# A last stage of attention-like operations on zeros, behind the experts

## The chip, the cores and the metric

The program runs on one core of one Trainium2 chip. The metric is the device time of the whole program in microseconds (us). The engines are named as in the profile: PE (TensorE; PEld its weight loads), DVE (VectorE), ACT (ScalarE), POOL (GpSimd), SP (SyncE, which issues most transfers). SBUF and PSUM are the on-chip memories; matmuls write to PSUM.

## The reference, cut to what matters

One layer on 32 sequences of 64 rows and 256 features, with a context of 1601 rows per sequence:

```python
x = x + xattn(layernorm(x), ctx, ctx)     # 16 heads of 16
x = x + circuit_block(layernorm(x))       # cumprod of cosines, a feed-forward of 1024, two norms
x = x + experts(layernorm(x))             # 1 shared and 7 routed experts, top 2, hidden width 704
return x
```

Everything that is returned is computed by the kernel before. The change adds nothing to it.

## The kernel before, in words

`build` calls two functions one after the other. `attention_and_circuit` holds cross attention and the circuit block, `experts` the routed feed-forward. [...]

In attention, for each batch and each pair of heads, PE multiplies a block-diagonal query with the stacked keys into four PSUM banks (`scores`, L952, 96 rows of the array, 402 columns, fp32r), DVE scales the scores and takes their minimum in one instruction with an accumulator (`take_scores`, L636), ACT takes the exponent with a sum (L459), PE turns the probabilities in pieces of 128 x 128 (`turn`, L963, fp32 transposes), ACT copies them out of PSUM (L453), and `weigh` (L983) multiplies them with the values: fp32 matmuls whose weights are 32 columns wide, four of them side by side at PSUM partitions 0, 32, 64 and 96. Keys and values of the next batch are projected in between by `three` (L915 to L917, fp32r in three products). [...]

The circuit block follows in the same nc.Block, in an order that is written out for each engine (`DVE_ORDER`, `ACT_ORDER`, `PE_ORDER`, `POOL_ORDER`).

In the experts, 30 blocks of 256 tokens go through gate and up (L1657 to L1659 into `e_psg`), Silu on ACT (L1593), the split into high and low parts on ACT and DVE (L1603, L1403) and down (`e_psy`). POOL splits the down weights (L1327, L1330) and issues the indirect transfers (L1340, L1347); it has nothing to do in the last blocks. At the end DVE combines (`combine`, L1412), adds the last shared block (L1566), and SP stores the output in four pieces and waits for them:

```python
for q in range(NG):
    sp.wait_ge(combined, GT * (q + 1))
    sp.wait_ge(y_added, GT * (q + 1) // BJ)
    sp.dma_start(out[...], acc[...]).then_inc(stored, 16)      # L1313
sp.wait_ge(stored, 16 * NG)
```

That wait is the last thing in the program. `build` and `kernel` below are as they were before the change:

Of the kernel before, what the change touches and what calls it, by code (L numbers as in the profile page):

```python
# [6 lines left out]
F32 = mybir.dt.float32  # L7
F32R = mybir.dt.float32r
ALU = mybir.AluOpType
ACT = mybir.ActivationFunctionType  # L10
AX = mybir.AxisListType

P = 128
# [1744 lines left out]
                body(it)  # L1758


def build(nc, ins, out):

    def scratch(name, shape):
        return nc.dram_tensor(name, shape, F32, kind="Internal").ap()

    q_scr, x1_scr = scratch("q_scr", [2, D, TOK]), scratch("x1_scr", [NT - 1, P, D])
    rows_scr, ys_scr = scratch("rows_scr", [PLACES, D]), scratch("ys_scr", [PLACES + SLOTS * P, D])
    with nc.semaphore("out_stored") as out_stored, nc.sbuf_tensor("x1_mv", [P, NT, 2], F32) as x1_mv, nc.sbuf_tensor("x1_by", [P, 2, NT], F32) as x1_by, \
         nc.sbuf_tensor("x1_rs", [P, NT], F32) as x1_rs, nc.sbuf_tensor("x1_ex", [P, NT], F32) as x1_ex:
        kept = attention_and_circuit(nc, ins["ctxT"], ins["x"], q_scr, ins["wq"], ins["bq"], ins["wk"], ins["bk"], ins["wv"], ins["bv"], ins["wp"],  # L1770
                              ins["rows"], ins["ident"], x1_scr, x1_mv, x1_by, x1_rs, x1_ex, ins["w1"], ins["b1"], ins["w2"], ins["wr"], ins["rb"],
                              rows_scr, ins["wgu"], ins["wd"], ins["tri"], ins["counts"])
        experts(nc, out_stored, rows_scr, ys_scr, ins["wgu"], ins["wd"], *kept, out)


# [48 lines left out]
```

## Time and profile before

| what | value |
|---|---|
| time, median of 2 runs | 1943.74 us (1943.71 to 1943.76) |
| span of the profiled execution, first to last instruction | 1941.7 us |
| PE busy | 1876.6 us, 97% |
| DVE busy | 1468.1 us, 76% |
| ACT busy | 1136.1 us, 59% |
| POOL busy | 652.9 us, 34% |
| mean granted TensorE clock | 0.988 |

The span runs from the first to the last instruction on the core; the time of a run holds 2.0 us more (1943.74 - 1941.7) that lie around it. Busy shares are an average over stages: attention runs up to about 1435 us, the circuit block to about 1537 us, the experts to the end.

### The profile page before, as it was taken

To read this page: it belongs to the slowest core of one execution; us is meant where nothing else is said; L and a number is where in the kernel's file an instruction comes from. 1 tells how busy PE (TensorE), PEld (TensorE's weight loads), DVE (VectorE), ACT (ScalarE), POOL (GpSimd) and SP (SyncE) were. 2 spreads that over 40 slices of the span, in tenths; PEclk is the share of its full clock that TensorE was granted. 3 is DMA by queue.
4 is the path that set the end of the run, shared out by engine and by line. 5 is a ranking of instruction groups with operands and counts; after the bars stand their busy time and mean duration, and the time that the engine had idled before them with its cause. 6 is when DMAs were issued, how large, how long until landed. Compare 5 with 4: busy or idle time off the path is not lost. (4 is left out here: it accounts for less than half of the span.)

```text
span 1941.7 us, 46658 instructions
## 1 busy us (share of the span) xinstructions
PE 1876.6 (97%) x18832; PEld 1777.8 (92%) x18832; DVE 1468.1 (76%) x2796; ACT 1136.1 (59%) x1921; POOL 652.9 (34%) x643
## 2 busy tenths in 40 slices
PE   7899999999999999999999999999879889999998
PEld 5899999999999999999999999999867789999998
DVE  6777778777777777777777778777788567766667
ACT  2465666666566656666665566656765436665552
POOL 3222223322222323222223232223031126888860
PEclk9899999999999999999999999999989799999999
DMA  8666666666666666666666666667510236666633
GB/s 272 170 155 162 156 174 169 164 157 159 161 153 167 170 167 167 157 158 157 159 167 164 170 165 162 156 163 189 149 60 23 76 118 209 225 220 218 229 115 132
DMA packets 146790, 313.85 MB, mean 162 GB/s; under 512 B 57888, under 2 KB 77216, under 8 KB 143120
## 3 DMA queue, kind: packets, MB, share of 16 engines
q1 hardware_dynamic: 140672, 295.03, 56.2%
q0 software_dynamic: 4752, 13.38, 2.3%
q8 instruction: 149, 2.44, 0.5%
q10 hardware_dynamic: 1152, 2.47, 0.5%
q14 instruction: 65, 0.53, 0.1%
HBM read 134.20 MB, written 18.35 MB: 79 GB/s over the span
## 5 line engine op out<-in xcount | busy, mean ns | idle before, releaser
L453 ACT COPY a_pT<-a_pst 128x512 f32<-128x512 f32 x768 | 421.2, 583 | 409.0 <-PE a_pst L963 409.0
L459 ACT ACTIVATE a_probs<-a_probs,a_nmax 128x1601 f32<-128x1601 f32 x256 | 418.8, 1636 | 140.0 <-DVE a_probs L636 139.8
L636 DVE TENSOR_SCALAR_CACHE_REDUCE a_probs<-a_pss 128x1608 f32<-128x1608 f32 x256 | 467.3, 1825 | 12.8 <-PE a_pss L952 12.3
L963 PE MATMUL a_pst<-a_id,a_probs 128*128 128x128 f32 (+1 forms) x3328 | 452.6, 275 | 13.7 <-ACT a_pT L453 11.5
L963 PEld LDWEIGHTS a_pst<-a_id,a_probs 128*128 128x128 f32 (+1 forms) x3328 | 382.8, 141 | 51.1 <-issue 21.0
L355 POOL TENSOR_TENSOR a_tick<-a_tick 128x1 f32<-128x1 f32 x62 | 12.0, 193 | 953.4 <-DMA a_raw<-in_ctxT 892.1
L654 DVE TENSOR_SCALAR a_khi<-a_psk,a_bk 128x402 fp32r<-128x402 f32 x250 | 158.5, 634 | 142.9 <-PE a_psk L917 141.3
L360 POOL TENSOR_TENSOR a_clo<-a_raw,a_chi 128x402 fp32r<-128x402 f32 x240 | 247.0, 1060 | 4.8
L952 PE MATMUL a_pss<-a_kst,a_bd 96*128 96x402 f32 x1024 | 240.7, 357 | 6.4 <-DVE a_v L661 5.6
L915 PE MATMUL a_pso<-a_whi,a_chi 128*128 128x256 f32 (+1 forms) x806 | 241.9, 300 | 0.0
L917 PE MATMUL a_pso<-a_whi,a_clo 128*128 128x256 f32 (+1 forms) x806 | 227.2, 282 | 0.0
L916 PE MATMUL a_pso<-a_wlo,a_chi 128*128 128x256 f32 (+1 forms) x806 | 227.1, 282 | 0.0
L952 PEld LDWEIGHTS a_pss<-a_kst,a_bd 96*128 96x128 f32 x1024 | 184.3, 190 | 20.0 <-issue 12.5
L983 PE MATMUL a_pso<-a_pT,a_v 128*32 128x128 f32 x6656 | 196.9, 275 | 0.0
L1657 PE MATMUL e_psg<-e_xh,e_guh 128*128 128x256 f32 x660 | 189.7, 287 | 5.3 <-DVE e_hl L1403 3.8
L915 PE MATMUL a_psk<-a_chi,a_whi 128*128 128x402 f32 x500 | 194.2, 388 | 0.0
L983 PEld LDWEIGHTS a_pso<-a_pT,a_v 128*32 128x32 f32 x6656 | 179.4, 111 | 12.8 <-issue 12.5
L1658 PE MATMUL e_psg<-e_xl,e_guh 128*128 128x256 f32 x660 | 186.8, 283 | 0.0
L1659 PE MATMUL e_psg<-e_xh,e_gul 128*128 128x256 f32 x660 | 186.6, 283 | 0.0
L916 PE MATMUL a_psk<-a_clo,a_whi 128*128 128x402 f32 x500 | 173.4, 347 | 0.0
L917 PE MATMUL a_psk<-a_chi,a_wlo 128*128 128x402 f32 x500 | 173.3, 347 | 0.0
L656 DVE SCALAR_TENSOR_TENSOR a_klo<-a_psk,a_bk,a_khi 128x402 fp32r<-128x402 f32 x250 | 159.0, 636 | 9.0
(251 smaller groups left out, 3511.7 us busy)
## 6 DMA issues: line engine op xcount, KB each, us to landing
a_kst<-a_khi SPq DMA_DIRECT2D x1008, 100.5 KB, 2.6
a_kst<-a_klo SPq DMA_DIRECT2D x504, 100.5 KB, 2.6
a_raw<-in_ctxT SPq DMA_DIRECT2D x60, 804.0 KB, 5.5
f_gur<-in_wgu SPq DMA_DIRECT2D x24, 1408.0 KB, 6.2
f_dr<-in_wd SPq DMA_DIRECT2D x24, 768.0 KB, 7.2
a_bd<-q_scr SPq DMA_DIRECT2D x192, 32.0 KB, 2.0
e_big<-ys_scr SPq DMA_DIRECT2D x8, 512.0 KB, 6.7
a_pT<-in_ctxT SPq DMA_DIRECT2D x2, 1608.0 KB, 9.3
```

Source lines behind the costliest of these rows:

```text
L360: last = nc.gpsimd.tensor_tensor(out=c_lo[:, s, k, cols], in0=src[:, cols], in1=c_hi[:, s, k, cols].bitcast(F32), op=ALU.subtract)
L453: nc.scalar.copy(pT[:, p % HALF, 4 * i:4 * i + 4, :], ps_t[:, i % 2, :].rearrange("p (t q) -> p t q", q=P)).then_inc(t_copied_act, 1)
L459: nc.scalar.activation(pr, pr, ACT.Exp, bias=nmax[:, b, p:p + 1], scale=-1.0, accum_out=esum[:, b, p:p + 1]).then_inc(probs_ready, 1)
L636: nc.vector.tensor_scalar(probs[:, p % 2, :].rearrange("p (b k) -> p b k", b=QK), ps_s[:, :, 0:KQ], -SCALE, None, ALU.mult, ALU.min, accum ...
L915: nc.tensor.matmul(out, a[0], b[0], start=start, stop=False)
L916: nc.tensor.matmul(out, a[0], b[1], start=False, stop=False)
L917: return nc.tensor.matmul(out, a[1], b[0], start=False, stop=stop)
L952: mm = nc.tensor.matmul(ps_s[:, q, 0:KQ], bd[:, b, p, :], k_st[:, p, q * KQ:(q + 1) * KQ], start=True, stop=True)
L963: mm = nc.tensor.transpose(ps_t[0:r, i % 2, (t % 4) * P:(t % 4 + 1) * P], probs[:, p % 2, t * P:t * P + r], a_id_sb[:])
L983: mm = nc.tensor.matmul(ps_o[32 * j:32 * j + 32, 0:P], v_sb[0:r, b, t, 32 * p:32 * p + 32], pT[0:r, j, t, :], start=(t == 0), stop=(t == K ...
L1657: nc.tensor.matmul(out, a[0], b[0], start=start, stop=False)
L1658: nc.tensor.matmul(out, a[0], b[1], start=False, stop=False)
```

## The change

A third function, `shapes`, is called behind `experts`, in a block of its own. It allocates buffers of its own in SBUF and all eight PSUM banks, sets its inputs to zero on POOL, loads the identity, and runs other shapes of attention's operations on them. W is 416. Nothing of it is stored.

```diff
+def shapes(nc, identity):
...
+        @block.gpsimd
+        def _(pool):
+            for z in (a[:], b[:], kf[:], qf[:], kr[:].bitcast(F32), qr[:].bitcast(F32), zero[:]):
+                nc.gpsimd.memset(z, 0.0).then_inc(ready, 1)
+            pool.wait_ge(ready, 7)
+            nc.gpsimd.tensor_tensor(out=small[0:32, 0:16], in0=a[0:32, 0, 0:16], in1=a[0:32, 0, 16:32], op=ALU.add).then_inc(ready, 1)
+            nc.gpsimd.tensor_tensor(out=e[:, 0], in0=a[:, 0], in1=a[:, 1], op=ALU.add).then_inc(ready, 1)
+            nc.gpsimd.tensor_copy(e[:, 1], a[:, 1]).then_inc(ready, 1)
+
+        @block.tensor
+        def _(pe):
+            pe.wait_ge(ready, 7)
+            pe.wait_ge(loaded, 16)
+            for r in range(2):
+                for g in range(4):
+                    for j in range(4):
+                        nc.tensor.matmul(bank[32 * g:32 * g + 32, j, 0:W], qf[32 * j:32 * j + 32, 32 * g:32 * g + 32], kf[32 * j:32 * j + 32, :], start=True, stop=True)
+            nc.tensor.matmul(bank[:, 7, 0:W], qr[:], kr[:], start=True, stop=True)
+            for r in range(2):
+                for j in range(4):
+                    nc.tensor.matmul(bank[:, j, 0:W], qf[32 * j:32 * j + 32, :], kf[32 * j:32 * j + 32, :], start=True, stop=True)
+            nc.tensor.matmul(bank[:, 7, 0:W], qr[:], kr[:], start=True, stop=True)
+            for r in range(4):
+                for j in range(4):
+                    nc.tensor.matmul(bank[:, j, 0:W], qr[32 * j:32 * j + 32, :], kr[32 * j:32 * j + 32, :], start=True, stop=True)
+            nc.tensor.matmul(bank[:, 7, 0:W], qr[:], kr[:], start=True, stop=True)
+            for r in range(4):
+                for j in range(2):
+                    nc.tensor.matmul(bank[:, j, 0:W], qr[64 * j:64 * j + 64, :], kr[64 * j:64 * j + 64, :], start=True, stop=True)
+            nc.tensor.matmul(bank[:, 7, 0:W], qr[:], kr[:], start=True, stop=True)
+            for r in range(2):
+                for g in range(2):
+                    for j in range(4):
+                        nc.tensor.matmul(bank[64 * g:64 * g + 64, j, 0:W], qf[32 * j:32 * j + 32, 64 * g:64 * g + 64], kf[32 * j:32 * j + 32, :], start=True, stop=True)
+            nc.tensor.matmul(bank[:, 7, 0:W], qr[:], kr[:], start=True, stop=True).then_inc(tiled, 1)
+            for r in range(8):
+                nc.tensor.matmul(bank[:, 5, 0:P], qr[0:96, :], kr[0:96, 0:P], start=True, stop=True)
+            for r in range(8):
+                nc.tensor.transpose(bank[:, 6, 0:P], kf[:, 0:P], ident[:])
+            for r in range(8):
+                mm = nc.tensor.transpose(bank[:, 6, 0:P], kf[:, 0:P], ident[:])
+                mm = nc.tensor.matmul(bank[:, 7, 0:W], qr[:], kr[:], start=True, stop=True)
+            mm.then_inc(tiled, 1)
+
+        @block.vector
+        def _(dve):
+            dve.wait_ge(tiled, 2)
+            nc.vector.tensor_reduce(mx[:], bank[:, 0:4, 0:W], AX.X, ALU.max).then_inc(reduced, 1)
+            for u in range(4):
+                nc.vector.tensor_scalar(c[:, u], bank[:, u, 0:W], -1.0, None, ALU.mult, ALU.min, accum_out=mn[:, u:u + 1]).then_inc(reduced, 1)
+            dve.wait_ge(reduced, 5)
+            nc.vector.transpose(d[:].rearrange("p u k -> p (u k)"), a[:].rearrange("p u k -> p (u k)")).then_inc(reduced, 1)
+            dve.wait_ge(reduced, 6)
+            nc.vector.transpose(d[:, 0], bank[:, 0, 0:W]).then_inc(reduced, 1)
+            dve.wait_ge(reduced, 7)
+            nc.vector.tensor_reduce(mx[:], a[:], AX.X, ALU.max).then_inc(reduced, 1)
+            nc.vector.tensor_scalar(d[:], a[:], -1.0, None, ALU.mult, ALU.min, accum_out=mn[:, 4:5]).then_inc(reduced, 1)
+            dve.wait_ge(reduced, 9)
+            nc.vector.tensor_copy(mn[0:32, 5:6], mn[32:64, 4:5]).then_inc(reduced, 1)
+            nc.vector.tensor_copy(d[:], a[:]).then_inc(reduced, 1)
+
+        @block.scalar
+        def _(act):
+            act.wait_ge(ready, 7)
+            act.wait_ge(tiled, 2)
+            act.wait_ge(reduced, 9)
+            for u in range(4):
+                nc.scalar.activation(b[:, u], bank[:, u, 0:W], ACT.Exp, bias=zero[:], scale=-1.0, accum_out=sums[:, u:u + 1]).then_inc(raised, 1)
+            act.wait_ge(raised, 4)
+            for u in range(2):
+                nc.scalar.activation(b[:, u], bank[:, u, 0:W], ACT.Exp, bias=zero[:], scale=-1.0).then_inc(raised, 1)
+            act.wait_ge(raised, 6)
+            nc.scalar.copy(e[:, 2:4], bank[:, 2:4, 0:W]).then_inc(raised, 1)
+            act.wait_ge(raised, 7)
+            nc.scalar.activation(b[:], a[:], ACT.Exp, scale=-1.0).then_inc(raised, 1)
+
+        @block.sync
+        def _(sp):
+            sp.dma_start(ident[:], identity).then_inc(loaded, 16)
+            sp.wait_ge(raised, 8)
+            sp.wait_ge(reduced, 11)
+            sp.wait_ge(ready, 10)
...
         experts(nc, out_stored, rows_scr, ys_scr, ins["wgu"], ins["wd"], *kept, out)
+        shapes(nc, ins["ident"])
```

## Rows read from the trace of the kernel before

**Rows 1.** Timeline, POOL's last instruction and the end: start us, length us, engine, operation.
```profile
1888.37 0.96 POOL L1347 DMA_INDIRECT ys_scr<-e_yb,e_yat  x1 [0.30 <-issue]
...
1933.44 0.28 PE L1717 MATMUL e_psy<-e_dh,e_hh 128*128 128x256 f32 x1
1937.73 0.69 DVE L1566 TENSOR_TENSOR f_x<-e_psy,f_x 128x512 f32<-128x512 f32 x1
1938.49 0.37 SPq L1313 DMA_DIRECT2D out<-f_x  x1
```
**Rows 2.** Timeline where the attention block ends and the experts' block begins.
```profile
1536.67 0.27 DVE L908 TENSOR_TENSOR f_logits<-f_psl,f_rb 128x112 f32<-128x112 f32 x1 [4.88 <-PE f_psl L1171]
1537.24 0.10 POOL L1333 MEMSET e_tick<- 128x1 f32 x1 [5.64 <-POOLq L91]
```
**Rows 3.** Timeline of POOL: memsets of the circuit block.
```profile
1420.28 0.55 POOL L428 MEMSET f_c<- 128x256 f32 x1 [20.81 <-PE a_pss L952]
1420.68 1.00 POOL L429 MEMSET f_w<- 128x1024 f32 x1
1421.63 0.31 POOL L430 MEMSET f_qhd<- 128x256 f32 x1
```
**Rows 4.** Transfers: the identity's load; count, KB of one, median us from issue to landing.
```profile
f_id<-in_ident SPq DMA_DIRECT2D x1, 64.0 KB, 3.9
```
**Rows 5.** Timeline of PE: tiled values matmuls, transposes, fp32r products of 402 columns.
```profile
1002.80 3.05 PE L983 MATMUL a_pso<-a_pT,a_v 128*32 128x128 f32 x104
1006.62 1.04 PE L963 MATMUL a_pst<-a_id,a_probs 128*128 128x128 f32 x8
1009.65 0.35 PE L916 MATMUL a_psk<-a_clo,a_whi 128*128 128x402 f32 x1
1009.84 0.34 PE L917 MATMUL a_psk<-a_chi,a_wlo 128*128 128x402 f32 x1
```
**Rows 6.** L983 by source: what PE idled for before it (us, times).
```profile
  issue: 12.5, 64
```
**Rows 7.** Timeline of PE: fp32 matmuls of 512 columns, first after the start, then later.
```profile
12.20 5.80 PE L1012 MATMUL a_pss<-q_xT,a_raw 128*128 128x512 f32 x8 [0.68 <-ACT q_xT L467]
24.32 7.11 PE L1012 MATMUL a_pss<-q_xT,a_raw 128*128 128x512 f32 x16
```
**Rows 8.** Stretches: window, length, busy us (records) of PE, PEld, DVE, ACT, POOL, PEclk, DMA.
```profile
1546.00:1548.00 2.00, 2.00 (x11) 2.00 (x11) 1.83 (x7) 0.38 (x1) 0.18 (x1) 0.50 0.00 0
1548.00:1552.00 4.00, 4.00 (x32) 4.00 (x32) 3.24 (x8) 1.99 (x5) 3.92 (x4) 0.87 0.00 0
```
**Rows 9.** DVE groups by shape: count, busy us, mean ns of one, idle before.
```profile
L636 DVE TENSOR_SCALAR_CACHE_REDUCE a_probs<-a_pss 128x1608 f32<-128x1608 f32 x256 | 467.3, 1825 | 12.8 <-PE a_pss L952 12.3
L636 DVE DVE_READ_ACCUMULATOR a_probs<-a_pss 128x1 f32 x256 | 21.1, 82 | 0.0
L741 DVE TENSOR_SCALAR f_t<-f_u 128x512 f32<-128x512 f32 x8 | 3.3, 417 | 0.0
L864 DVE TENSOR_TENSOR_SCAN f_t<-f_c,f_hd 128x1024 f32<-128x1024 f32 x2 | 4.6, 2284 | 0.0
L1432 DVE TENSOR_REDUCE e_ty<-f_logits 128x16 f32<-128x112 f32 x1 | 0.3, 270 | 0.3 <-PEq L91 0.3
```
**Rows 10.** ACT groups by shape.
```profile
L459 ACT ACTIVATE a_probs<-a_probs,a_nmax 128x1601 f32<-128x1601 f32 x256 | 418.8, 1636 | 140.0 <-DVE a_probs L636 139.8
L459 ACT ACTIVATION_READ_ACCUMULATOR a_probs<-a_probs,a_nmax 128x1 f32 x256 | 47.7, 186 | 0.0
L616 ACT ACTIVATE f_hT<-f_psh,f_b 128x256 f32<-128x256 f32 x32 | 14.0, 470 | 11.5 <-PE f_psh L1141 10.2
L616 ACT ACTIVATE f_hT<-f_psh,f_b 128x512 f32<-128x512 f32 x16 | 10.2, 684 | 7.9 <-PE f_psh L1141 7.7
```
**Rows 11.** Timeline of ACT: the load of Silu's table and the first Silu.
```profile
1543.59 1.28 ACT L1593 ACT_TABLE_LOAD   x1
1546.22 0.38 ACT L1593 ACTIVATE e_sg<-e_psg 128x256 f32<-128x256 f32 x1 [1.35 <-PE e_psg L1659]
```

More of the change, by code:

```diff
@@ L1758, in _ @@
                 body(it)
+def shapes(nc, identity):
+    with ExitStack() as ctx:
+        sb = lambda n, s, d=F32: ctx.enter_context(nc.sbuf_tensor(n, s, d))
+        sem = lambda n: ctx.enter_context(nc.semaphore(n))
+        W = 416
+        a, b, c = sb("s_a", [P, 4, W]), sb("s_b", [P, 4, W]), sb("s_c", [P, 4, W])
+        kr, qr = sb("s_kr", [P, W], F32R), sb("s_qr", [P, P], F32R)
+        kf, qf = sb("s_kf", [P, W]), sb("s_qf", [P, P])
+        ident, d = sb("s_id", [P, P]), sb("s_d", [P, 4, W])
+        mx, mn, sums, zero = sb("s_mx", [P, 4]), sb("s_mn", [P, 8]), sb("s_su", [P, 4]), sb("s_ze", [P, 1])
+        small, e = sb("s_sm", [P, P]), sb("s_e", [P, 4, W])
+        bank = ctx.enter_context(nc.psum_tensor("s_ps", [P, 8, 512], F32))
+        ready, tiled, reduced, loaded, raised = sem("s_r"), sem("s_t"), sem("s_re"), sem("s_tu"), sem("s_ra")
+        block = ctx.enter_context(nc.Block())
+        @block.gpsimd
[76 more added lines that the diff above has]
+            sp.wait_ge(ready, 10)
```

## The prediction

> **What bounds the kernel now.** I read the page's busy shares first: PE is at 97%, but that says nothing of this change, because nothing that exists is edited. So the question is only what lies between the last work of the experts and the end, and how long the new chain is. The timeline of the end [rows 1] shows PE done at 1933.7, DVE's last addition done at 1938.42, the last store issued at 1938.49; SP waits for its landing, and the span ends at 1941.7, 3.2 us after the issue. A block ends with a meeting of all engines: at the earlier border DVE ended at 1536.94, and POOL, idle for 5.64 us by then, started at 1537.24 [rows 2]. SP reaches the new border only when the output has landed, so POOL, though idle since 1889 [rows 1], can't start early. Everything new is appended.
>
> Inside the new block the engines stand in one row: POOL's seven memsets release PE, PE's last record releases DVE, DVE's ninth operation releases ACT, ACT's eighth releases SP. The cost is the sum of these four stretches.
>
> **The sum.** *Border:* 0.3 us [rows 2].
>
> *POOL.* A memset of 1024 is followed by the next after 0.95 us, (1.00 - 0.31) / 768 is 0.90 ns per element [rows 3]. Seven memsets of 1664, 1664, 416, 128, 416, 128 and 1 columns cost 1.5 + 1.5 + 0.38 + 0.12 + 0.38 + 0.12 + 0.1, 4.1 us; the first after a long idle time took 0.55 where the same size took 0.31 later [rows 3], and the last has to be seen by PE, so 4.5 us. The identity lands within 3.9 us [rows 4], under the memsets; without that cover it would cost its own 4.3 us. POOL's three last operations run under PE: nothing.
>
> [...]
>
> *DVE.* A reduction of 112 elements takes 270 ns, the scaled minimum of 1608 takes 1825 [rows 9]; both lie on one line of 1.04 ns per element. Reduction of 1664 in PSUM 1.89; four scaled minima of 416 at 0.59, each with a read of 0.08 that partly overlaps, 2.4; the same two on SBUF 1.89 + 1.97; gaps 0.15. DVE's two reads of PSUM wait for PE alone. The block transposes have no row. Bounds for 1664: 0.95 at the rate of the SBUF scaling (512 in 0.42), 3.7 at the scan's (1024 in 2.28) [rows 9]; I take the line that every one-pass operation holds, 1.89, and 0.59 for the 416 in PSUM. Sum 10.8 us. The last two DVE operations run beside ACT's longer part: nothing.
>
> *ACT.* Exp of 1601 takes 1.64, its sum's read 0.19; out of PSUM 256 take 0.47 and 512 take 0.68 with a bias [rows 10], 0.84 ns per element, so 416 take 0.60. Four exponents with sums, their ends partly overlapping: 4 x 0.75 = 3.0; two without 1.15; a copy of 832 at most 0.95, taken as 0.85, since it has no bias; Exp of 1664 1.65; gaps 0.1: 6.7 us. Exp needs its table back after Silu. The row shows such a load of 1.28 us started at 1543.59, while the Silu behind it waited for PE until 1546.22 [rows 11]: the load goes ahead of the wait, so here it hides under POOL to DVE and I count nothing.
>
> [...]
>
> *Hand-overs* between engines 4 x 0.1, *end* 0.2.
>
> Sum: 0.3 + 4.5 + 16.8 + 10.8 + 6.7 + 0.4 + 0.2 = 39.7 us. The profiled span becomes 1941.7 + 39.7 = 1981.4; the median of the runs shown, 1943.74, stands 2.0 above the span, so 1983.4 us.
>
> **The rivals.** The measurement tells about 2% from no change: 1982.6 us, a rise of 38.9. The forecast is 0.8 above it, so the rivals decide the sign as much as the size.
>
> *Weights load in parallel too; not slower by 2%.* Place: the four groups of row tiles and the 16-tile group. PE takes 12.6 instead of 16.8: 1979.2 us. It decides as soon as the PE stretch is under 16.0 us. For it: 0.028 fits streaming over four tiles as well as weights. [...]
> [...]
>
> *Only column tiles run side by side.* L983 is all that the trace shows. Group one then costs 8.7, the second 5.7, the third 3.0, the fourth 1.5, the fifth 5.7, the rest as before: 32 us, 1998.6 us. [...]
>
> *All in order:* 56 us, 2022.6 us. L983 speaks against it, but its tiles differ in columns from one record to the next, while here the four neighbours share them.
>
> *The clock stays at half:* products on zeros in small tiles do not wake it. Weight-bound groups stay, streaming doubles: 19.7 us, 1986.3 us.
>
> *The stage is not purely behind:* POOL starts its memsets while the output lands: 4.5 less, 1978.9 us. Rows 2 speak against it.
>
> **How the numbers follow.** Forecast 0.47, its own range 1981 to 1986.5, about 7 in 10 of it above 1982.6. Weights in parallel 0.19. Only columns 0.17. All in order 0.05. Clock 0.08. Not behind 0.02. The rest, 0.02, is spread. Slower: 0.33 + 0.17 + 0.05 + 0.07 + 0.01 = 0.63. Nothing in an appended stage makes the rest faster by 2%: 0.01. Same: 0.36. The range starts at 1979, which leaves out half of the fastest cases (the transpose at 0.95 lies there too), and ends at 2000, which takes in the column case and leaves out the last: about 2 in 10 outside.
>
> **What would show it.** Span to 1941.7 unchanged and the first memset at about 1941.8; PE's first record 4.5 us later; PEclk 0.50 in its first 5 us; a start every 0.11 us among the 32-row fp32r products (0.05: weights in parallel; 0.19: no row tiles). DVE's two reductions at 1.89, its long transpose at 1.89. ACT's table load before 1975. The prediction is wrong if the PE stretch lies outside 12 to 20 us or if another engine's work moves ahead of the border.

## The result and the profile after

| | before | changed kernel |
|---|---|---|
| median | 1943.74 us | 1982.16 us (1981.58 to 1982.74) |
| ratio | 1 | 1.0204, 95% interval 1.0174 to 1.0234 |
| profiled execution's span | 1941.7 us | 1979.7 us (the execution took 1981.58) |

Forecast were 1983.4 us and a span of 1981.4. A second set, five runs of the changed kernel (below), has the ratio 1.0193, 1.0173 to 1.0213. The kernel is slower for certain; whether by more or less than 2% neither set can tell, as both intervals hold 1.02.

The busy times, engine by engine, with their share of the span and their instructions:

```profile
PE 1894.9 (96%) x19005; PEld 1788.9 (90%) x19005; DVE 1481.6 (75%) x2812; ACT 1144.3 (58%) x1934; POOL 661.0 (33%) x653
```

They hardly differ from before and say nothing of the cost: what is new lies behind the old end. The timeline of the last 43 us says it (start us, length us, engine, line, operation, count, in brackets the idle time before and what released it); it answers to [rows 1] and, for the border, to [rows 2]:

```profile
1938.36 0.37 SPq L1313 DMA_DIRECT2D out<-f_x  x1
1941.57 1.49 POOL L1780 MEMSET s_a<- 128x1664 f32 x1 [52.40 <-POOLq L1187]
...
1944.41 0.44 POOL L1780 MEMSET s_kf<- 128x416 f32 x1
...
1945.63 3.44 PE L1793 MATMUL s_ps<-s_kf,s_qf 32*32 32x416 f32 x64 [12.06 <-POOL s_ze L1780]
...
1949.00 0.71 PE L1794 MATMUL s_ps<-s_kr,s_qr 128*128 128x416 f32 x1
1949.65 2.66 PE L1797 MATMUL s_ps<-s_kf,s_qf 32*128 32x416 f32 x16
...
1952.63 1.03 PE L1801 MATMUL s_ps<-s_kr,s_qr 32*128 32x416 f32 x16
...
1955.33 1.65 PE L1810 MATMUL s_ps<-s_kf,s_qf 32*64 32x416 f32 x32
...
1957.20 1.01 PE L1813 MATMUL s_ps<-s_kr,s_qr 96*128 96x128 f32 x8
...
1958.05 1.06 PE L1815 MATMUL s_ps<-s_id,s_kf 128*128 128x128 f32 x8
...
1961.55 1.89 DVE L1824 TENSOR_REDUCE s_mx<-s_ps 128x4 f32<-128x1664 f32 x1 [23.26 <-PE s_ps L1818]
1963.36 0.58 DVE L1826 TENSOR_SCALAR_CACHE_REDUCE s_c<-s_ps 128x416 f32<-128x416 f32 x1
...
1965.51 1.91 DVE L1828 STREAM_TRANSPOSE s_d<-s_a 128x1664 f32<-128x1664 f32 x1
1967.46 0.62 DVE L1830 STREAM_TRANSPOSE s_d<-s_ps 128x416 f32<-128x416 f32 x1
...
1971.89 1.28 ACT L1844 ACT_TABLE_LOAD   x1 [41.37 <-DVE s_d L1833]
...
1973.19 0.61 ACT L1844 ACTIVATE s_b<-s_ps,s_ze 128x416 f32<-128x416 f32 x1
...
1977.71 1.59 ACT L1851 ACTIVATE s_b<-s_a 128x1664 f32<-128x1664 f32 x1
```

The brackets carry the reading. Each engine's first record names the engine before it: POOL's last memset releases PE, PE's last product DVE, DVE's ninth operation ACT. POOL's seventh memset, which raises `ready` to 7, ends at 1945.58, and PE, held by `wait_ge(ready, 7)`, starts at 1945.63; PE's last product ends at 1961.51 and DVE starts at 1961.55; DVE's ninth operation ends at 1971.79 and ACT's load starts at 1971.89. Nothing overlaps across these three borders, so the stage is the sum of stretches between them. The first memset stands 3.21 us behind the start of the last store's issue, and in [rows 1] the old span ends 3.2 us behind the same issue: the new stage begins where the old kernel ended, and the border itself took 0.0 us. POOL, which had been idle for 52.40 us, and SP, which loads the identity, start there at the same 1941.57.

| stretch, us | forecast | changed kernel | the same, run again |
|---|---|---|---|
| border | 0.3 | 0 | 0 |
| POOL: first memset to PE's first record | 4.5 | 4.1 | 4.1 |
| PE: to DVE's first record | 16.8 | 15.9 | 14.5 |
| DVE: to ACT's table load | 10.8 | 10.3 | 10.4 |
| ACT's table load | 0 | 1.3 | 1.3 |
| ACT: first exponent to the last one's end | 6.7 | 6.1 | 6.1 |
| hand-overs and end | 0.6 | 0.4 (end alone; hand-overs lie in the stretches) | 0.4 |
| sum | 39.7 | 38.1 | 36.7 |

The clock, in stretches of 2 us: window, length, then busy us and records of PE, PEld, DVE, ACT and POOL, then PEclk. It is at 0.50 of full speed up to 1951.7 and at 1.00 from there; 1951.7 is worked out from the 0.58, and lies 6.1 us behind PE's first record.

```profile
1948.00:1950.00 2.00, 2.00 (x36) 0.64 (x9) 0.00 (x0) 0.00 (x0) 0.00 (x0) 0.50 0.00 0
1950.00:1952.00 2.00, 2.00 (x16) 0.87 (x12) 0.00 (x0) 0.00 (x0) 0.00 (x0) 0.58 0.00 0
1952.00:1954.00 2.00, 2.00 (x24) 1.07 (x20) 0.00 (x0) 0.00 (x0) 0.00 (x0) 1.00 0.00 0
```

### The profile page after: what moved, and what is told of

Its sections match the earlier page's. It is cut to its first block and busy times, and to the rows that moved or that the text cites. A ratio compares the mean times of both kernels' runs of the same rounds, so it can differ in the third digit from the quotient of the medians.

```text
span 1979.7 us, 47059 instructions
## 1 busy us (share of the span) xinstructions
PE 1894.9 (96%) x19005; PEld 1788.9 (90%) x19005; DVE 1481.6 (75%) x2812; ACT 1144.3 (58%) x1934; POOL 661.0 (33%) x653
## 5 line engine op out<-in xcount | busy, mean ns | idle before, releaser
L453 ACT COPY a_pT<-a_pst 128x512 f32<-128x512 f32 x768 | 421.5, 583 | 406.6 <-PE a_pst L963 406.6
L963 PE MATMUL a_pst<-a_id,a_probs 128*128 128x128 f32 (+1 forms) x3328 | 453.8, 275 | 12.7 <-ACT a_pT L453 10.4
L355 POOL TENSOR_TENSOR a_tick<-a_tick 128x1 f32<-128x1 f32 x62 | 12.1, 195 | 950.8 <-DMA a_raw<-in_ctxT 942.0
L983 PE MATMUL a_pso<-a_pT,a_v 128*32 128x128 f32 x6656 | 196.3, 274 | 0.0
L983 PEld LDWEIGHTS a_pso<-a_pT,a_v 128*32 128x32 f32 x6656 | 178.8, 110 | 12.7 <-issue 12.4
```

The source lines that it names most:

```text
L453: nc.scalar.copy(pT[:, p % HALF, 4 * i:4 * i + 4, :], ps_t[:, i % 2, :].rearrange("p (t q) -> p t q", q=P)).then_inc(t_copied_act, 1)
L963: mm = nc.tensor.transpose(ps_t[0:r, i % 2, (t % 4) * P:(t % 4 + 1) * P], probs[:, p % 2, t * P:t * P + r], a_id_sb[:])
L983: mm = nc.tensor.matmul(ps_o[32 * j:32 * j + 32, 0:P], v_sb[0:r, b, t, 32 * p:32 * p + 32], pT[0:r, j, t, :], start=(t == 0), stop=(t == K ...
```

## The experiments

Runs of one and the same kernel differ by several us in all that comes before the new stage (the nine runs of the kernel before beside the first experiments lie from 1940.26 to 1950.51). So a term of one or two us is read from the stage in the traces, not from the totals. "Stage" is below the time from the first memset to the end of the span, "PE stretch" that from PE's first record of the stage to DVE's first. Line numbers shift by a few where an edit adds or removes lines.

### again: the changed kernel, nothing edited, five rounds

> The changed kernel once more, unedited, for a narrower interval. Sum of stretches (forecast's theory): 1982 to 1983 us, ratio 1.020; the new stage's stretches as in the first trace: POOL 4.0 us, PE 15.9, DVE 10.3, ACT with its table load 7.4. A rival, that the two runs (1981.58 and 1982.74) differ because PE's half-clock stretch varies, expects the PE stretch to differ by 0.5 us or more from 15.9.

Measured: 1982.09 us (1978.42 to 1983.61), before 1943.44, ratio 1.0193 (1.0173 to 1.0213). Its profiled execution took 1978.7 us, span 1976.8, stage 36.7. PE's timeline:

```profile
1944.17 3.29 PE L1793 MATMUL s_ps<-s_kf,s_qf 32*32 32x416 f32 x64 [12.06 <-POOL s_ze L1780]
1947.39 0.46 PE L1794 MATMUL s_ps<-s_kr,s_qr 128*128 128x416 f32 x1
1947.78 1.68 PE L1797 MATMUL s_ps<-s_kf,s_qf 32*128 32x416 f32 x16
```

the loads of the first weights (PEld), which rounds6_half below comes back to:

```profile
1944.16 0.29 PEld L1793 LDWEIGHTS s_ps<-s_kf,s_qf 32*32 32x32 f32 x32 [12.27 <-POOL s_ze L1780]
```

and the clock:

```profile
1946.00:1947.00 1.00, 1.00 (x32) 0.20 (x22) 0.00 (x0) 0.00 (x0) 0.00 (x0) 0.50 0.00 0
1947.00:1948.00 1.00, 1.00 (x21) 0.41 (x9) 0.00 (x0) 0.00 (x0) 0.00 (x0) 0.91 0.00 0
```

The same program, another PE stretch: 14.5 us instead of 15.9. The clock rose 3.0 us behind PE's first record instead of 6.1, so the second group ran at full clock (1.61 us from its start to the next, instead of 2.59) and the full product ahead of it took 0.39 instead of 0.65. The expectation of an unchanged 15.9 fell, and its rival, a stretch that varies with the half clock by 0.5 us or more, held. In three later kernels that leave PE's number and shapes of products alone the stretch was 14.6 to 14.7, and the clock rose 3.2 to 3.4 us after PE's start; the first trace is the long case, by 1.3 us.

### one_wait: ACT keeps only its last wait

```diff
-            act.wait_ge(ready, 7)
-            act.wait_ge(tiled, 2)
             act.wait_ge(reduced, 9)
```

> ACT waits only for the ninth DVE operation; the waits for POOL and PE, which that one implies, are gone. Theory A (with several waits ahead of it the table load stands behind the last; with one it goes ahead as for Silu): the load leaves the chain, ACT starts Exp at about 0.1 us after DVE's reduction, 1.3 us less, 1980.8 us. Theory B (the load always stands behind the wait here, since DVE's release is what it waits for): no change, load again directly behind DVE's ninth operation, 1982.1 us.

Measured: 1979.54 us (1976.89 to 1983.22), ratio 1.0189 (1.0169 to 1.0209), stage 35.5. ACT's timeline:

```profile
1939.31 1.28 ACT L1842 ACT_TABLE_LOAD   x1 [11.04 <-PEq L1187]
1968.28 0.61 ACT L1842 ACTIVATE s_b<-s_ps,s_ze 128x416 f32<-128x416 f32 x1 [27.68 <-DVE s_d L1833]
```

The load now stands at the very start of the block, under the memsets. From DVE's first record to the first exponent it is 10.28 us, against 11.65 in the run above: 1.4 us saved, which is the load's 1.28 and hardly more. The intervals of the totals overlap, so the totals show no gain; the gain is read from the stretch alone.

### table_first: an exponent of one column ahead of the long waits

```diff
             act.wait_ge(ready, 7)
+            nc.scalar.activation(warm[:], zero[:], ACT.Exp)
             act.wait_ge(tiled, 2)
```

> One Exp of a single column on zeros, behind the wait for POOL and ahead of those for PE and DVE, so that the table is loaded while PE works. Both theories: the load starts at about 1945.6 us and costs nothing, the ACT stretch is 6.1 to 6.2 us instead of 7.4, total 1980.8 us. [...]

Measured, one run: 1976.75 us, stage 35.6.

```profile
1939.38 1.28 ACT L1841 ACT_TABLE_LOAD   x1 [11.04 <-PEq L1187]
1943.41 0.20 ACT L1841 ACTIVATE s_wa<-s_ze 128x1 f32<-128x1 f32 x1 [2.75 <-POOL s_ze L1780]
```

The saving is that of the run above, by another edit. The load was expected behind the wait for POOL, and is ahead of it. In the three traces with one wait before the first exponent the load passed it and stood at the block's start (1939.31 in one_wait, 1939.38 here, 1941.49 in three_edits); in the nine with three waits it stood behind the last (1971.89 in the first trace, 1969.03 in "again"). Two waits were not tried.

### whole_array: the five tiled groups as full products, the same number of each

```diff
-matmul(bank[32 * g:32 * g + 32, j, 0:W], qf[32 * j:32 * j + 32, 32 * g:32 * g + 32], kf[32 * j:32 * j + 32, :], ...)
+matmul(bank[:, j, 0:W], qf[:], kf[:], ...)
```

and likewise in the other four groups.

> The five groups of tiled products as the same number of products on the whole 128 x 128 array, same columns. It computes other products of zeros. Theory (tiles ran side by side before): the five groups cost 64 x 0.36, 16 x 0.36, 16 x 0.19, 8 x 0.19 and 32 x 0.36 us, 45 us with the slow clock's part in place of 9.5; total about 2018 us. Rival (tiles gave little and the array takes zeros quickly, or the records are modelled too short): the PE stretch grows by less than 15 us.

Measured, one run: 2014.69 us, stage 72.6.

```profile
1944.25 24.05 PE L1793 MATMUL s_ps<-s_kf,s_qf 128*128 128x416 f32 x64 [12.05 <-POOL s_ze L1780]
...
1968.33 5.75 PE L1797 MATMUL s_ps<-s_kf,s_qf 128*128 128x416 f32 x16
...
1974.10 3.15 PE L1801 MATMUL s_ps<-s_kr,s_qr 128*128 128x416 f32 x16
...
1978.96 11.33 PE L1810 MATMUL s_ps<-s_kf,s_qf 128*128 128x416 f32 x32
1989.81 0.68 PE L1811 MATMUL s_ps<-s_kr,s_qr 128*128 128x416 f32 x1
```

From group start to the full product behind it: 23.57, 5.26, 2.99, 1.49 and 10.85 us, against 3.22, 1.61, 0.96, 0.95 and 1.59 with tiles. So tiles that lie in different rows of the array do run side by side, although their products go to all 128 output partitions: four of them 3.3 and 3.1 times as fast, two of them 1.6 times. The 36 us more answer the rivals "only columns side by side" and "all in order": neither holds. This run also gives the price of streaming 416 columns: at full clock the fp32 records of the fifth group start 0.349 us apart and the fp32r records of the third 0.187. At half clock, in the first 2.9 us of the first group, fp32 records start 0.69 us apart (1945.10, 1945.79, 1946.49, 1947.18), twice as far.

### columns_first: in the first and the fifth group the column tiles change fastest

```diff
-                for g in range(4):
-                    for j in range(4):
+                for j in range(4):
+                    for g in range(4):
```

> In groups one and five the tiles beside each other in columns follow directly, those in other rows later. Theory (each tile has its own queue, order does not matter): group one 3.4 us, group five 1.6 us, as before. Rival (records start in order, so neighbours with different rows share the way out and neighbours with different columns don't): group five falls or rises by 0.5 us or more.

Measured, one run: 1979.4 us, stage 36.9, PE stretch 14.7. The first group took 3.37 us (3.2 to 3.4 in the others that begin cold), the fifth 1.58 (1.59). The order of the tiles changes nothing.

### rounds6: six times as many rounds of each tiled group

```diff
-            for r in range(2):
+            for r in range(12):
```

in the first, second and fifth group, and 24 for 4 in the third and fourth.

> Six times the rounds in each of the five tiled groups (384, 96, 96, 48 and 192 records), all but the first ones at full clock. Theory of streaming (records share the array by tiles): 0.36/16, 0.36/4, 0.19/4, 0.19/2, 0.36/8 us a record: 0.022, 0.09, 0.047, 0.095, 0.045. Theory of weights one after another (the forecast's): 0.028, 0.11, 0.11, 0.11, 0.055. Stage longer by about 35 us by the first, 45 by the second.

Measured, one run: 2009.66 us. PE's timeline, a group a line:

```profile
1944.53 12.40 PE L1793 MATMUL s_ps<-s_kf,s_qf 32*32 32x416 f32 x384 [12.04 <-POOL s_ze L1780]
...
1957.24 8.66 PE L1797 MATMUL s_ps<-s_kf,s_qf 32*128 32x416 f32 x96
...
1966.22 4.76 PE L1801 MATMUL s_ps<-s_kr,s_qr 32*128 32x416 f32 x96
...
1971.30 4.82 PE L1805 MATMUL s_ps<-s_kr,s_qr 64*128 64x416 f32 x48
...
1976.44 8.64 PE L1810 MATMUL s_ps<-s_kf,s_qf 32*64 32x416 f32 x192
```

The difference to the unedited run, divided by the records added, is the price of one record, free of the clock's rise and of what a group costs once (in all of these traces an fp32 product is two records, 64 for the 32 of group one, and an fp32r product is one, 16 for the 16 of group three):

| group | tiles at a time | us per record | streaming / tiles | once per group |
|---|---|---|---|---|
| 1: 32 x 32, fp32 | 16 | 0.0285 | 0.349 / 16 = 0.0218 | not separable from the clock |
| 2: 32 x 128, fp32 | 4 | 0.0874 | 0.349 / 4 = 0.0873 | 0.2 |
| 3: 32 x 128, fp32r | 4 | 0.0466 | 0.187 / 4 = 0.0468 | 0.2 |
| 4: 64 x 128, fp32r | 2 | 0.095 | 0.187 / 2 = 0.0935 | 0.2 |
| 5: 32 x 64, fp32 | 8 | 0.0436 | 0.349 / 8 = 0.0436 | 0.2 |

The last column is what is left of the unedited group (for the third 0.96 - 16 x 0.0466). With 416 columns groups two to five are bound by streaming, and no cost of weights shows. Group one is not; the next kernel asks what binds it.

### rounds6_half: the same, from the second round on with 208 columns

```diff
-matmul(bank[:, j, 0:W], qf[32 * j:32 * j + 32, :], kf[32 * j:32 * j + 32, :], ...)
+matmul(bank[:, j, 0:W // (1 + (r > 0))], qf[32 * j:32 * j + 32, :], kf[32 * j:32 * j + 32, 0:W // (1 + (r > 0))], ...)
```

> As with six times the rounds, but from the second round on 208 columns instead of 416 in the five tiled groups. Pitches with 416 columns were 0.0285, 0.0874, 0.0466, 0.095 and 0.0436 us a record. If streaming over the tiles sets them, they halve: 0.044, 0.024, 0.048 and 0.022 in groups two to five. If a cost that does not depend on the columns lies under them (weights of each record, 0.028 for 32 columns of weights in group one), group one stays at 0.028 and others stop at a floor above the half. The two theories differ most in group one: 0.028 against 0.014.

Measured, one run: 2000.09 us; half of the columns is left out in 11 of 12 rounds (23 of 24 in the third and fourth group). PE's timeline; a line that joins records of both sizes shows the first one's shape:

```profile
1946.71 6.74 PE L1793 MATMUL s_ps<-s_kf,s_qf 32*32 32x416 f32 x255 [12.04 <-POOL s_ze L1780]
1954.11 2.42 PE L1793 MATMUL s_ps<-s_kf,s_qf 32*32 32x208 f32 x128 [0.66 <-issue]
...
1958.78 4.85 PE L1797 MATMUL s_ps<-s_kf,s_qf 32*128 32x416 f32 x96
...
1963.94 3.01 PE L1801 MATMUL s_ps<-s_kr,s_qr 32*128 32x416 f32 x96
...
1967.27 3.01 PE L1805 MATMUL s_ps<-s_kr,s_qr 64*128 64x416 f32 x48
```

From start to the full product behind it the second to the fifth group took 4.78, 2.94, 2.93 and 4.75 us instead of 8.60, 4.69, 4.75 and 8.57. The two fp32 groups (second and fifth) halve: on one tile a record starts 0.176 us after the one before, instead of 0.349. The two fp32r groups do not: 0.112 us on one tile, where half of 0.187 would be 0.093. So groups three and four meet the floor above the half that the expectation named, 0.028 and 0.056 us a record. It is close to the 0.11 of the transposes in [rows 5], but four or two tiles pay it at the same time.

The first group took 11.68 instead of 12.33, although 352 of its 384 records stream half as much: against the unedited run 0.026 us for each added record, after 0.0285. So streaming does not bind it. Loading the weights one after another does not either: the PEld line under "again" has 32 loads of 32 columns in 0.29 us, 0.009 each, at the half clock. What is left, by inference, is how fast the instructions come. The first 32 records of the group, which stood ready while PE waited for POOL, start mostly 7 ns apart inside a round of 16 tiles; from the 33rd on most starts are 17 ns apart, at a clock of 0.50 ("again") and at 1.00 (rounds6 and here) alike, while the streaming of whole_array takes twice as long at 0.50 (0.69 us a record against 0.349). Here two idle times of 0.66 and 1.60 us put down to issue come on top, before and behind the part that the second line joins, in which 128 records came 0.019 us apart; the kernel with 416 columns throughout has no such gap. All this speaks for the supply of instructions (the group's 32 products in the unedited kernel are 64 MATMUL and 64 LDWEIGHTS records). No run changes the supply by itself, so it stays an inference.

### full_last: four of the five full products moved behind the fifth group

```diff
-            nc.tensor.matmul(bank[:, 7, 0:W], qr[:], kr[:], start=True, stop=True)
             for r in range(2):
                 for j in range(4):
```

and likewise behind the second, third and fourth group; the four stand behind the fifth, ahead of the one that was there.

> The four full products that stand between the tiled groups are moved behind the fifth group, where the fifth one stands: same work, five changes of tile shape instead of ten. Theory (a change between a tile shape and the whole array costs 0.1 us each, 0.39 - 0.19 for two): one change between tile shapes each remains, so 4 x 0.1 us less, 0.4 us. Rival of the forecast (0.2 us per change): 0.8 us less. Third (changes are free and 0.39 is the product's own weights): 0.

Measured, one run: 1980.4 us, stage 36.0, PE stretch 13.8, 0.8 us less than the 14.6 to 14.7 of its like.

```profile
1954.97 0.46 PE L1807 MATMUL s_ps<-s_kr,s_qr 128*128 128x416 f32 x1
1955.27 0.35 PE L1808 MATMUL s_ps<-s_kr,s_qr 128*128 128x416 f32 x1
1955.46 0.35 PE L1809 MATMUL s_ps<-s_kr,s_qr 128*128 128x416 f32 x1
1955.64 0.35 PE L1810 MATMUL s_ps<-s_kr,s_qr 128*128 128x416 f32 x1
```

Starts 0.19 us apart, where between two tiled groups a full product takes 0.39. So a change of tile shape cost 0.2 us each way. The expectation counted the changes wrongly: groups two and three have the same tiles (32 x 128), so the edit takes away five changes and not four, of nine between the first group and the fifth full product. Four of them are the 0.8 us that the full products lost (1.85 to 1.06 us for the five). The fifth does not show in this total: groups two and three together took 2.52 us, against 2.57 in "again", but the clock rose only 3.7 us after PE's start here, 0.4 us into group two. In three_edits, where both groups ran at full clock, they took 2.36, 0.2 less.

### warm_clock: 28 full products ahead of the first group

```diff
-            for z in (a[:], b[:], kf[:], qf[:], kr[:].bitcast(F32), qr[:].bitcast(F32), zero[:]):
+            for z in (kr[:].bitcast(F32), qr[:].bitcast(F32), a[:], b[:], kf[:], qf[:], zero[:]):
...
+            pe.wait_ge(ready, 2)
+            for r in range(28):
+                nc.tensor.matmul(bank[:, 7, 0:W], qr[:], kr[:], start=True, stop=True)
```

> The fp32r inputs are zeroed first, and PE runs 28 full products on them (whole array) while POOL zeroes the rest; the rest of the stage is as in the change. Theory (groups one and two are slow only because the clock stood at 1.2 GHz): they go from 3.4 and 2.6 us to 1.8 and 1.5, and the two full products beside them shrink; PE's stretch from 15.9 to about 13 us, total about 1979.3 us. Rival (group one is bound by its weight loads and 0.053 us a record is their price at any clock): group one stays at 3.0 or more.

Measured, one run: 1982.44 us, stage 39.3, 2.6 longer than the unedited one.

```profile
1941.93 7.32 PE L1790 MATMUL s_ps<-s_kr,s_qr 128*128 128x416 f32 x28 [8.61 <-POOL s_qr L1780]
1949.17 2.03 PE L1796 MATMUL s_ps<-s_kf,s_qf 32*32 32x416 f32 x64
```

The products took 7.2 us, about 3.9 past POOL's last memset, so the total that was expected is missed: I had given them too much of the cover. What was to be seen is there all the same: at full clock the first group takes 1.96 us instead of 3.2 to 3.4.

### warm_short: nine products instead of 28

> As with the 28 products ahead, but nine of them, 9 x 0.37 = 3.3 us, which end before POOL's last memset. Theory (what was lost with 28 was only their own time past POOL's last memset; the clock rises 3 to 6 us after PE begins, whatever it works on): group one at 2.0 to 2.4 us instead of 3.3, PE's first group still 4.0 us behind the first memset, stage 35.5 us instead of 36.7. Rival (the first full-clock work waits until after group one anyway): no gain, stage 36.7.

Measured, one run: 1984.26 us, stage 36.5 (what precedes the stage came late: its last store was issued some 4 us later than in the changed kernel). The first group took 2.97 us; the clock was still at 0.50 over 1951 to 1952, while PE had begun at 1946.54. The first group gained about 0.3 us and the stage 0.2, 1.2 expected: a missed expectation. Nine products fit under the memsets but did not bring the full clock in time; it rose 5.9 us after the first of them.

### border_only: the new block holds nothing but a memset of one column

> The stage holds nothing but one memset of one column on POOL in a block of its own; all else of it is left out. It prices the border by itself. Forecast: 0.3 us at the front and 0.2 at the end. Theory from the trace of the change (its first memset came 3.2 us after the last store's issue, where the span of before ended): the memset starts 3.2 us after the last issue and the span ends within 0.5 us of it. Rival (each block costs a fetch of code or a drain): 1 us or more.

Measured, one run: 1941.74 us, span 1939.5; before, beside it, 1944.16 (1941.82 to 1947.78). The whole computation of the new stage is left out, so this prices the border.

```profile
1938.87 0.10 POOL L1770 MEMSET s_ze<- 128x1 f32 x1 [52.29 <-DVEq L1763]
```

The last store's issue started at 1935.67; the memset stands 3.2 us behind it, and the span ends 0.6 us behind the memset's start (within 0.5 was expected). That end belongs to the stage's tail; the border adds nothing that a trace could show.

### three_edits: one_wait, nine products ahead and the full products last, together

> The three edits together: ACT waits for DVE alone, nine products ahead of group one, the full products side by side behind group five. Same work otherwise. Gains of 1.25, 1.2 and 0.8 us add up: stage 33.5 us instead of 36.7, ratio about 1.0175. Rival (they share a cover, so the sum is less): 34.5 us or more.

Measured, five rounds: 1977.32 us (1976.35 to 1980.35), before 1944.16, ratio 1.0171 (1.0155 to 1.0187). Stage 34.1, against 36.7 of the unedited run.

```profile
1942.12 3.49 PE L1790 MATMUL s_ps<-s_kr,s_qr 128*128 128x416 f32 x9 [8.61 <-POOL s_qr L1780]
1945.55 3.00 PE L1796 MATMUL s_ps<-s_kf,s_qf 32*32 32x416 f32 x64
1948.48 1.68 PE L1799 MATMUL s_ps<-s_kf,s_qf 32*128 32x416 f32 x16
```

Of the 2.6 us, 1.4 are the table's, 0.3 the first group's (2.93 instead of 3.22) and 1.0 the five changes of shape (0.8 in the full products, 0.2 in groups two and three); the single terms are rounded. The expected 33.5 is missed by what the nine products did not bring. It is the fastest form of the stage that was measured; the kernel without the stage stays faster, since the stage computes nothing that the output needs.

## Why the prediction came out as it did

**Right: the place.** Everything new is appended, four engines stand in one row, and nothing moves ahead of the border. The timeline after shows each step, and no run contradicts it.

**Right: DVE, ACT and POOL by lines through the rows.** The reductions took 1.89 as forecast. The block transposes, for which no row stood, took 1.91 and 0.62 with 1.89 and 0.59 taken: of the two bounds, 0.95 and 3.7, neither; in fp32 this operation holds the line of the reduction and of the scaled minimum in [rows 9]. It is not the line of "every one-pass operation", as I wrote: the scaling of 512 in 0.42 us in the same rows lies off it, and the stage's copy of 1664 took 1.03. ACT came 0.6 below and DVE 0.5, mostly since the read of a sum overlaps with the next operation more than I took: the exponents with sums stand 0.58 us apart and not 0.75, the minima 0.51 and not 0.6. The copy of 832 took the 0.85 that it was taken for; that a copy is shorter than an operation with a bias the trace of before shows at 512 columns out of PSUM, 0.58 us (L453, COPY) against 0.68 (L616, ACTIVATE, [rows 10]), though these are two operations and the bias by itself was not varied. The 0.1 for each hand-over and the 0.2 for the end were estimates without a row: the traces have 0.05 from POOL to PE, 0.04 from PE to DVE, 0.10 from DVE to ACT, and 0.4 at the end. POOL's 4.5 were 4.1: the memsets cost what they were taken for, and of the 0.4 added for the first one after a long idle time and for the hand-over nothing shows (the first took 1.49 and the second 1.48 us; PE started 0.05 us after the last ended).

**Wrong: "the weights that each record loads one after another".** I read 0.028 per 32 columns and 0.11 per 128 as one cost. In groups two to five no such cost exists between tiles: 16 fp32r records of 32 rows would be 1.8 us by it, and 0.96 were measured, 0.0466 a record, which is streaming over four tiles. The 0.11 of [rows 5] came back where records follow each other on the whole array or on 96 rows of it (the transposes started 0.11 apart, 0.90 for eight, and so did the fp32r products of 96 rows and 128 columns); on one tile fp32r records come to nearly the same floor, 0.112, only with 208 columns (rounds6_half), and four tiles pay it side by side. The prediction had named the sign itself: a start every 0.11 us for its theory, 0.05 for weights in parallel. This is what the rival "weights load in parallel too" expected, and its bound, a PE stretch under 16.0, was met by both traces, 15.9 and 14.5. It had a chance of 0.19 and should have had more: the forecast and it fitted the same 0.028, and the 0.11 that I read as one cost with it came from the whole array.

**Right: 0.2 us for each change of tile shape** [rows 6]. The rival's 12.6 us (its terms add up to 12.51) left it out. Against its terms the second trace has 0.89 more in the five full products and 0.54 in groups three to five, which are these changes; 0.92 more in group one and 0.34 from the 96-row group on, since a pair does take 0.30; and 0.69 less in group two, which ran at full clock. That gives 14.51, as measured.

**Mis-sized: the first group.** 2.3 us forecast, 3.2 to 3.4 measured. The 64 records that the sum took for 32 fp32 products are in the trace (x64). Two parts. The price of a cold record, 0.57, came from a mean in [rows 7] over eight records that were not all slow: their starts are 0.85 us apart (1.02 once) up to 15.78 and then 0.43. Scaled to 416 columns that is 0.69, which whole_array shows too, and the rounds of 16 tiles start 0.69 us apart (1944.17, 1944.86, 1945.56, 1946.25 in "again"): four rounds are 2.8 us and not 2.3. The rest, 0.4 to 0.6, is that later records start 17 ns apart, so the tiles of a round do not run quite together, and the end of the last ones. At full clock the group takes 1.96 us.

**Mis-sized: the half clock.** "5 us of new work at half rate" was an estimate from two places. The records of this stage show from 3.0 to 6.1 us, between runs of one program, and the first of the two traces has the long one. That alone is 1.4 us, and only a second run of the same kernel could tell it from the change. The traces show the clock as 0.50 and 1.00 of full speed; the 1.2 and 2.4 GHz of the forecast follow from the streaming as an estimate, if a clock takes one column. In warm_clock full fp32r products of 416 columns start 0.347 us apart at 0.50, 1.2 columns per ns, and 0.187 apart at 1.00, 2.2 per ns. In whole_array fp32 records of 416 columns start 0.69 apart at 0.50, twice the 0.347, and this factor of two is all that is shown of "streams 128 columns twice"; counted twice, 416 columns in 0.349 us at 1.00 are 2.4 per ns. In the traces the long and the short cases go with the time between the clock's fall and PE's first record (last section).

**Wrong: "the load goes ahead of the wait".** [rows 11] show it for one wait; here three stood before the first exponent and the load behind them, on the path, with 1.3 us. Both edits that leave a single wait before the first exponent bring it back to the block's start (1939.31 and 1939.38). That Exp needed its table back after Silu came true: all twelve traces of the stage with exponents have one load of 1.28 us ahead of the first. Moving it gained 1.4 in all. ACT had been idle for 41.37 us before the load, so what a load costs behind work in flight is not tested here. The sign that the prediction gave, a load before 1975, came true (1971.89) and told nothing: it allowed a load on the path.

**Why the sum was good.** -0.3 border, -0.4 POOL, -0.9 PE, -0.5 DVE, +1.3 table, -0.6 ACT and -0.2 end make -1.6, and the span is 1.7 short of the forecast. Inside PE the same again: the third group was 0.8 shorter than forecast, the first 1.1 longer. The time is right to 1.2 us in part by luck, because errors cancel. On which side of 2% it lies, a matter of 0.8 us in the forecast, could not be had from terms of this accuracy; the chances of 0.36 and 0.63 said as much.

## What to carry to other kernels

Price an appended stage as a chain: find each engine's first record, name its releaser, and sum the stretches; each stretch then shows its own errors, which the total hides. Products in row tiles with 416 columns took their streaming (0.349 us a record in fp32, 0.187 in fp32r) divided by the tiles that fit, plus 0.2 us at each change of tile shape, so group them by shape; with 208 columns the fp32r ones stopped at 0.11 us a record on each tile, and 32 x 32 tiles stayed at 0.026 to 0.029 us a record with either. The first Exp behind Silu brought a table load of 1.28 us. With a single wait ahead of it, or an Exp of one column early, the load lay off the path; with three waits it lay on it: look where the load lands.

## What the runs showed of the hardware beyond expectation

- After a pause of 12.1 us the half clock lasted 2.9 to 3.7 us from PE's first record in seven traces, 4.2 in rounds6_half and 6.1 in the changed kernel's first trace. With full products ahead of the tiles, after a pause of 8.6 us, it was 3.9, 5.8 and 5.9. The traces order these by how long before PE's first record the clock had fallen to 0.50: begun 4.3 or 4.4 us after the fall, 5.9 and 5.8 us of half clock; 6.3 after, 3.9; 6.9 to 7.3 after, 3.4 down to 2.9; 7.6 after, 6.1; 9.5 and 9.9 after, 4.2 and 3.7. No edit was made to set that time, so this is an order in twelve traces and not a tested cause.
- A record of a 32 x 32 tile in fp32 took 0.0285 us with 416 columns and on average 0.026 with 208. Most starts stand 17 ns apart at either clock (7 ns where the records had waited), and 32 loads of 32 columns of weights stood in 0.29 us, 0.009 each ("again").
- Group five, tiles of 32 x 64, ran eight at a time: 0.0436 us a record against 0.349, 8 times as fast as full products; with its changes of shape the whole group of 32 records was 6.8 times as fast (1.59 us against 10.85).
- A block transpose in fp32 ran at the rate of the reduction (1.89 us for 1664), 1.91 us for 1664 elements per partition out of SBUF and 0.62 for 416 out of PSUM; the copy of 1664 in fp32 took 1.03.
- The end of a block added 0.0 us behind the last store: the first memset of the stage stood 3.21 us behind the start of the last store's issue, in border_only 3.2, and the old span ended 3.2 us behind it. POOL had been idle for 52.40 us and started at 1941.57, together with SP.
